# A language-model tower on eight cores: the embedding table loaded transposed, with the identity in the first load

**Trace summary.** How to read it: one execution, slowest core, us unless ns; L and a number is a source line. 1 busy time by engine, 2 the same in 40 slices (tenths; PEclk the granted TensorE clock), 3 DMA queues, 4 the chain that set the end, 5 groups by cost and what they waited for, 6 DMA issues and landing times.

```text
span 108.4 us, 3074 instructions; the slowest of 8 cores (105.2 to 108.4 us)
## 1 busy us (share of the span) xinstructions
PE 97.6 (90%) x924; PEld 58.3 (54%) x924; DVE 75.7 (70%) x255; ACT 67.1 (62%) x165; POOL 33.2 (31%) x44
## 2 busy tenths in 40 slices
PE   3939999999997997998999989999999999999960
PEld 1235879888864872354845544554543443454530
DVE  1372806865988989799989789984796885236760
ACT  4039776747977947794357877707568477758400
POOL 6551170002030055375707204430500021814630
PEclk9999999999999999999999999999999999999999
DMA  1879199940000000000000000000000000000011
GB/s 34 197 216 317 68 273 190 218 158 0 0 0 0 6 0 0 3 3 0 6 0 9 0 3 0 6 0 0 6 0 0 0 6 0 6 0 0 0 54 48
DMA packets 1760, 4.96 MB, mean 46 GB/s; under 512 B 208, under 2 KB 848, under 8 KB 1616
## 3 DMA queue, kind: packets, MB, share of 16 engines
q1 hardware_dynamic: 1744, 4.76, 16.7%
HBM read 4.50 MB, written 0.26 MB: 44 GB/s over the span
## 4 chain that ended last, share of the span: by engine, by line
PE 73%; issue 6%; DMA 5%; DVE 5%; POOL 3%; ACT 3%; POOLq 1%; SPq 0%; DVEq 0%; ACTq 0%
PE PS L399 70%; DMA sm<-in_small 5%; POOL rstd_u L1654 2%; DVE probs L1439 1%; PE PS L751 1%; POOLq L107 1%; POOL yacc L1711 1%; DVE g L1309 1%; ACT square L918 1%; DVE h_res L1377 1%; DVE ytmp L1549 1%; PE PS L427 1%; ACT gring L918 1%; ACT pre L918 1%; DVE xn L1568 0%
## 5 line engine op out<-in xcount | busy, mean ns | idle before, releaser
L918 ACT ACTIVATE gring<-PS,sm 128x512 f32<-128x512 f32 x36 | 23.1, 683 | 9.9 <-PE PS L399 9.8
L399 PE MATMUL PS<-gring,w_sb 128*64 128x512 f32 x72 | 18.7, 598 | 0.0
L399 PE MATMUL PS<-idle 128*128 128x512 f16 (+1 forms) x45 | 12.9, 422 | 1.9 <-DVE idle L1188 1.9
L399 PE MATMUL PS<-xs,w_hi 128*64 128x512 f16 x72 | 14.2, 384 | 0.3 <-ACT gring L918 0.2
L399 PE MATMUL PS<-xs,w_lo 128*64 128x512 f16 x72 | 14.0, 379 | 0.0
L1654 POOL TENSOR_TENSOR rstd_u<-ve_u,minus_half 128x1 f32<-128x1 f32 x4 | 3.0, 759 | 21.2 <-ACT square L918 21.2
L399 PEld LDWEIGHTS PS<-xs,w_hi 128*64 128x64 f16 x72 | 4.6, 108 | 8.1 <-issue 6.8
L1532 DVE COPY mb<-PS 128x512 f32<-128x512 f32 x7 | 4.7, 686 | 5.0 <-PE PS L399 5.0
L1439 DVE TENSOR_TENSOR probs<-PS,decays 128x512 f32<-128x512 f32 x12 | 7.8, 679 | 0.5 <-PE PS L399 0.5
L1701 POOL TENSOR_TENSOR probs<-probs,decays 128x512 f32<-128x512 f32 x4 | 5.2, 1295 | 9.5 <-ACT probs L918 9.5
L399 PEld LDWEIGHTS PS<-idle 128*128 128x128 f16 x45 | 4.6, 111 | 6.2 <-issue 4.3
(11 more groups left out here) (234 smaller groups left out, 234.4 us busy)
## 6 DMA issues: line engine op xcount, KB each, us to landing
w_raw<-in_w SPq DMA_DIRECT2D x2, 576.0 KB, 8.3
tw<-in_towerw SPq DMA_DIRECT2D x1, 608.0 KB, 8.0
w_sb<-in_w SPq DMA_DIRECT2D x1, 576.0 KB, 10.7
ids_sb<-in_ids SPq DMA_DIRECT2D x1, 512.0 KB, 8.9
wa<-in_attnw SPq DMA_DIRECT2D x1, 470.0 KB, 3.5
words_sb<-in_words SPq DMA_DIRECT2D x1, 320.0 KB, 3.3
tw<-in_towerw SPq DMA_DIRECT2D x1, 256.0 KB, 6.4
sm<-in_small SPq DMA_DIRECT2D x1, 255.5 KB, 5.5
```

The costliest lines, as they stand in the source:

```text
L399: return nc.tensor.matmul(o, lhsT, rhs, start=start, stop=stop, skip_group_check=True)
L918: return nc.scalar.activation(o, i, f, **kw)
```

**Old kernel.**

| | us |
|---|---|
| median of 2 runs (lowest, highest) | 109.78 (109.36, 110.2) |
| profiled execution, its own time | 109.97 |
| its span on the slowest core (core 4) | 108.4 |
| spans of cores 0 to 7 | 106.0, 106.4, 105.9, 105.3, 108.4, 105.5, 108.1, 105.2 |
| busy on core 4: PE, DVE, ACT, POOL | 97.6, 75.7, 67.1, 33.2 |
| loads on core 4, KB and us from issue to landing: words | 320.0, 3.3 |
| small | 255.5, 5.5 |
| towerw, first part | 256.0, 6.4 |

**Computes.**

```
V, C, D = (64, 8, 128)            # vocabulary, positions in a chunk, width
h = emb[chunks] + pos[None, None, :, :]
local = h + _mlp2(_ln(h, lln_g, lln_b), lw1, lb1, lw2, lb2)
summ = local.mean(axis=2) @ pool_w + pool_b
...                               # three rounds of messages between chunks
logits = _ln(combined, fln_g, fln_b) @ head_w
...
h = h + _L0_attn_ref(_layernorm(h, axis=-1), ...)   # lightning attention, 8 heads, bias b_proj
h = h + _L0_ffn_ref(_layernorm(h, axis=-1), ...)    # shared and top-2 routed experts, biases b1, b2
```

**Patch.**

`words` now holds the embedding and the positions transposed (64 + 8 columns, 128 rows of the width) and the 128 columns of the identity: 200 columns in place of 640. VectorE adds them by broadcast into `htab`, now already transposed, 4 blocks of two positions each. TensorE transposes these blocks into four PSUM regions (`word_row`), from which VectorE takes the statistics and normalizes. `table_rows_of_words` multiplies with the identity as the weights. `small` loses the identity, `b_proj`, `b1` and `b2` (296 columns in place of 511); the three bias pieces travel with `w2`, the last load (1239 columns in place of 1152), and their readers wait for it. The idle matmuls are 7, 6 and 1 in place of 8 and 4. The semaphores of the mask copies of the second half become one.

```
-S_ID, S_TB, S_COL, S_SLOPE, S_SCOL, S_BPROJ, S_B1, S_B2 = 0, 128, 143, 151, 159, 160, 224, 242
-S_DIFF, S_NEGC, S_END = 247, 383, 511
+S_TB, S_COL, S_SLOPE, S_SCOL, S_DIFF, S_NEGC, S_END = 0, 15, 23, 31, 32, 168, 296
+R_EMB, R_POS, R_ID, R_END = 0, 64, 72, 200
+L_W2, L_BPROJ, L_B1, L_B2, L_END = 0, 1152, 1216, 1234, 1239
...
-        ident = sm[:, S_ID:S_ID + P]
+        words_sb = sb("words_sb", [P, R_END])
+        ident = words_sb[:, R_ID:R_ID + P]
...
+        def weights_loaded(h, pr):
+
+            return (s("m_loaded1"), pr + 1) if h == 1 else (s(f"m_loaded0{pr}"), 1)
...
+        def word_row(k):
+            return PS[:, (7, 2)[k // 2], k % 2 * DT:(k % 2 + 1) * DT]
...
-            sp.dma_start(w2_sb[:, :, :].rearrange("p t n -> p (t n)"), w2).then_inc(s("ld_ffn"), 16)
+            sp.dma_start(late[:, :], w2).then_inc(s("ld_ffn"), 16)
...
             def table_rows_of_words(k):
 
-                mm(PS[:, local_bank(k // 2), k % 2 * P:(k % 2 + 1) * P], htab[:, k, :], ident, start=k % 2 == 0, stop=False)
+                mm(PS[:, local_bank(k // 2), k % 2 * P:(k % 2 + 1) * P], ident, htab[:, k, :], start=k % 2 == 0, stop=False)
 
             pe.wait_ge(s("idle_ready"), 1)
-            keep_warm(6, 8, 512, True)
-
-            pe.wait_ge(s("ld_small"), 16)
-            pe.wait_ge(s("htab_ready"), 2)
+            keep_warm(6, 7, 512, True)
+
+            pe.wait_ge(s("ld_words"), 16)
+            for k in range(4):
+                pe.wait_ge(s("htab_ready"), k // 2 + 1)
+                nc.tensor.transpose(word_row(k), htab[:, k, :], ident).then_inc(s("word_rows"), 1)
+            keep_warm(6, 6, 512, True)
+
             table_rows_of_words(0)
             table_rows_of_words(1)
-            keep_warm(6, 4, 512, True)
+            keep_warm(6, 1, 512, True)
...
+            act.wait_ge(s("ld_ffn"), 16)
             for t in range(NT1):
                 gelu(0, t)
...
-            table_rows = [htab[:, k, :] for k in range(4)]
+            table_rows = [word_row(k) for k in range(4)]
 
             def table_words(g):
-                tt(htab[:, 2 * g:2 * g + 2, :], words_sb[:, 0:1, :].broadcast_to([P, 2, DT]),
-                   words_sb[:, 1 + 2 * g:3 + 2 * g, :], ALU.add).then_inc(s("htab_ready"), 1)
+                tt(htab[:, 2 * g:2 * g + 2, :].rearrange("p k (h v) -> p (k h) v", v=VOCAB),
+                   words_sb[:, R_EMB:R_EMB + VOCAB].rearrange("p (o v) -> p o v", o=1).broadcast_to([P, 4, VOCAB]),
+                   words_sb[:, R_POS + 4 * g:R_POS + 4 * g + 4].rearrange("p (c o) -> p c o", o=1)
+                   .broadcast_to([P, 4, VOCAB]), ALU.add).then_inc(s("htab_ready"), 1)
...
-            dve.wait_ge(s("htab_ready"), 1)
+            dve.wait_ge(s("word_rows"), 2)
             stats_sums("t", table_rows, PAIRS[0])
-            dve.wait_ge(s("htab_ready"), 2)
+            dve.wait_ge(s("word_rows"), 4)
             stats_sums("t", table_rows, (2,))
...
-                v.tensor_scalar(xt[:, k, :], htab[:, k, :], mv["t"][:, k, 0:1], rstd["t"][:, k:k + 1],
+                v.tensor_scalar(xt[:, k, :], word_row(k), mv["t"][:, k, 0:1], rstd["t"][:, k:k + 1],
                                 ALU.subtract, ALU.mult).then_inc(s("xt_ready"), 1)
...
             def bias_rows(h):
+                pool.wait_ge(s("ld_ffn"), 16)
                 pool.wait_ge(s("a_h"), C2 * (h + 1))
```

More of the change, by code:

```diff
@@ L120, in build @@
         slope_col = sm[0:D, S_SCOL:S_SCOL + 1]
-        bproj_bc = sm[:, S_BPROJ:S_BPROJ + D]
-        b1_sb = sm[:, S_B1:S_B1 + NT1]
-        b2_sb = sm[:, S_B2:S_B2 + 1 + E // 2]
+        late = sb("late", [P, L_END])
+        w2_sb = late[:, L_W2:L_W2 + NT1 * D].rearrange("p (t n) -> p t n", n=D)
+        bproj_bc = late[:, L_BPROJ:L_BPROJ + D]
+        b1_sb = late[:, L_B1:L_B1 + NT1]
+        b2_sb = late[:, L_B2:L_B2 + 1 + E // 2]
         tw = sb("tw", [P, T_END])
@@ L130, in build @@
         w1_lo = sb("w1_lo", [P, NT1, P], F16)
-        w2_sb = sb("w2_sb", [P, NT1, D])
         minus_half = sb("minus_half", [P, POS])
@@ L147, in build @@
         onehot = sb("onehot", [P, POS, NCHUNK], F16)
-        words_sb = sb("words_sb", [P, 5, DT])
         htab = sb("htab", [P, 4, DT])
@@ L176, in build @@
         self_raw, nbr_raw, xg, hT_ub = (htab[:, k, :] for k in range(4))
-        g_bx = words_sb[:, 0:2, :].rearrange("p k n -> p (k n)")[:, 0:TAB]
+        g_bx = sb("g_bx", [P, TAB])[:, :]
         state_map, update_map = (lnT[:, k * TAB:(k + 1) * TAB] for k in range(2))
@@ L371, in _ @@
         def _(sp):
-            sp.dma_start(words_sb[:, :, :].rearrange("p k n -> p (k n)"), words).then_inc(s("ld_words"), 16)
+            sp.dma_start(words_sb[:, :], words).then_inc(s("ld_words"), 16)
             sp.dma_start(sm[:, :], small).then_inc(s("ld_small"), 16)
@@ L774, in c_weights @@
                 elif h == 0:
-                    pe.wait_ge(s(f"m_loaded0{pr - 1}"), 1)
+                    pe.wait_ge(*weights_loaded(0, pr - 1))
                 elif pr >= 2:
-                    pe.wait_ge(s(f"m_loaded1{pr - 2}"), 1)
+                    pe.wait_ge(*weights_loaded(1, pr - 2))
                 for c2 in range(C2):
@@ L1095, in c_weights_copy @@
                 act.wait_ge(s("mb_mm"), E // 2 * h + pr + 1)
-                a(mb[:, h, pr, :], PS[:, weight_bank(h, pr), :], ACT.Copy).then_inc(s(f"m_loaded{h}{pr}"), 1)
+                a(mb[:, h, pr, :], PS[:, weight_bank(h, pr), :], ACT.Copy).then_inc(weights_loaded(h, pr)[0], 1)
             def gelu(h, t):
@@ L1531, in c_weights_copy @@
                 dve.wait_ge(s("mb_mm"), E // 2 * h + pr + 1)
-                v.tensor_copy(mb[:, h, pr, :], PS[:, weight_bank(h, pr), :]).then_inc(s(f"m_loaded{h}{pr}"), 1)
+                v.tensor_copy(mb[:, h, pr, :], PS[:, weight_bank(h, pr), :]).then_inc(weights_loaded(h, pr)[0], 1)
             def use_unit(h, unit):
@@ L1536, in use_unit @@
                 b2, pr = b2_sb[:, unit:unit + 1], unit - 1
-                if unit > 0:
-                    dve.wait_ge(s(f"m_loaded{h}{pr}"), 1)
+                if unit == 0:
+                    dve.wait_ge(s("ld_ffn"), 16)
+                else:
+                    dve.wait_ge(*weights_loaded(h, pr))
                     if h == 1 and pr >= 2:
@@ L1834, in laid_out @@
     slope_col = np.repeat(np.concatenate([w["slopes"], w["slopes"]]), DH)[:, None]
-    words = np.concatenate([np.concatenate([t["emb"], t["emb"]], axis=0),
-                            np.repeat(t["pos"].reshape(4, 2, DT).transpose(1, 0, 2).reshape(2, 4 * DT), VOCAB, axis=0)],
-                           axis=1)
+    words = np.concatenate([t["emb"].T, t["pos"].T, np.eye(P, dtype=np.float32)], axis=1)
     arrays = {
         "words": words, "consts": shape_constants(),
-        "small": np.concatenate([np.eye(P, dtype=np.float32), tb, constant_columns(), every(w["slopes"]), slope_col,
-                                 every(w["b_proj"]), np.stack(b1t, axis=1), b2, distances()], axis=1),
+        "small": np.concatenate([tb, constant_columns(), every(w["slopes"]), slope_col, distances()], axis=1),
         "towerw": np.concatenate([t["lw1"], tiles(t["lw2"], 2), tiles(t["msg_w1"], 2), t["msg_w2"].T,
@@ L1846, in laid_out @@
         "attnw": np.concatenate([np.concatenate([attnw, attnw], axis=0), row_maps()], axis=1), "w1": np.concatenate(w1t, axis=1),
-        "w2": np.concatenate(w2t, axis=1),
+        "w2": np.concatenate([*w2t, every(w["b_proj"]), np.stack(b1t, axis=1), b2], axis=1),
     }
```

**Predicted.** The slowest core's start of the first tower layer was taken to set the end: 8.91 + 0.6 = 9.5 us, plus 97.0, gives 106.5, 1.9 under 108.4; from 109.78 that leaves 107.9 us, range 106.9 to 109.2.

**Outcome.** Faster: a run takes 1.2% less time than it did.

| | before | after |
|---|---|---|
| median, us | 109.6 (10 runs) | 108.13 (11 runs) |
| ratio, with its 95% interval | | 0.9878 (0.9854 to 0.9903) |
| profiled execution, its own time | 109.97 | 108.2 |
| spans of the cores, us | 105.2 to 108.4 | 106.2 to 106.7 |

The medians are 1.5 us apart; the ratio, which leaves the longest executions out, says 1.2%.

A forecast was written before the change was run, and what follows sets the result against it.

The forecast's parts named there:

- The cause: Before the first tower layer: late identity in small starts the layer at 11.39 us on core 4, 8.91 on core 5.
- the identity's new place: Identity in a first load of 100 KB: transposes no longer await small, worth up to 2.5 us to both slow cores.
- The added step: Four transposes ahead of the statistics, from 5.0 us: statistics 0.3 to 0.5 us later, layer 0.6 after 8.91.
- the sum: Slowest core: layer at 9.5 us plus 97.0 gives span 106.5, 1.9 less than 108.4; median 109.78 becomes 107.9.
- a condition with a price of up to 1 us: Six further idle matmuls fit beneath the normalization if TensorE reaches the high level by then; otherwise up to 1 us.
- The 0.1 us for reading PSUM: Statistics and normalization ahead of the layer: reading PSUM adds 0.1 us, part of the 0.6 us later layer start.
- the earlier `words`: First load, a third as large: in and added by 5.0 us, when the seventh idle matmul ends.
- the 97.0 of the sum: Everything after the layer's start has the same length on every core: 97.0 us on core 4, 96.6 by the other figures.
- The way to slower: Late small or words, ScalarE delaying first gelus, transposes and idle matmuls on cold TensorE: 110.8 us; over 2% slower 0.06.

**Why the prediction was right in its cause and too large in its sum.**

**The cause: the second load was late on some cores, and TensorE was at its low clock level behind it.** The metric is the slowest core. In the kernel before, the second load, `small`, held the identity and was used at 6.70 to 7.10 us on three cores and at 4.85 to 5.53 on the others. On core 4 TensorE stood still for 1.81 us before it, then ran four idle matmuls at the low clock level, and began the first tower layer at 11.39 us; on core 5 the layer began at 8.91. The prediction read this from the trace and said that the slow cores would come down to the others. They did: the layer now begins at 9.49 to 9.91 us, and spans of 105.2 to 108.4 us became 106.2 to 106.7. That the late identity makes the slow cores is shown from three sides. With only the identity moved into the first load, `words`, the kernel before took 107.83 to 108.5 us. With only the bias rows moved out of `small` it took 108.11. With these moved and 87 unused columns put in their place, `small` was late again on four cores and the kernel took 110.06.

The prediction did not look at core 1, the third core with a late load. It used `small` at 6.70 us, TensorE stood still for 1.41 us, and yet the layer began at 9.43 and the span was 106.4 us:

```profile
6.86 0.68 PE L399 MATMUL PS<-sm,htab 128*128 128x128 f32 x4 [1.41 <-DMA sm<-in_small]
7.38 1.03 PE L399 MATMUL PS<-idle 128*128 128x512 f16 x4
...
9.43 1.97 PE L399 MATMUL PS<-lnT,tw 128*128 128x256 f32 x8
```

Its four idle matmuls ran at the high level. On core 4 they did not:

```profile
8.24 1.91 PE L399 MATMUL PS<-idle 128*128 128x512 f16 x4
```

The load came 0.4 us later there and the layer 1.96 us later. Against core 0, whose `small` was in time and whose layer began at 9.12, the late load cost core 1 0.3 us, and core 4, with the low level on top, 2.3. No run changed the level alone, but the chain of core 4 runs through these matmuls. In the kernel with the unused columns it was the same: two cores with `small` at 6.89 and 7.17 us ran the four in 1.03 us and began the layer at 9.61 and 9.89, one with 7.04 needed 1.55 us and began at 10.77, one with 7.23 needed 1.91 us and began at 11.79.

**What the prediction did not see: either part of the change was enough.** It gave the whole gain to the identity's new place. From the kernel before, 43.5 KB less in the second load do as much: the load was then used by 5.16 us on every core in one profiled execution and by 5.71 in another, and the kernel took 108.11 us. In the changed kernel the place does matter: with the identity back in `small`, used at 5.67 us at the latest, it took 109.42 us. The statistics now wait for TensorE's transposes, and these for the identity. On one core TensorE stood still for 0.85 us before it and, at the high level, began the layer at 10.44 us, 0.95 later than the changed kernel's earliest cores; on another it stood for 0.74 us, ran its six idle matmuls at the low level and began at 11.44. In the kernel before, core 1 lost only 0.3 us by a standstill of 1.41, because most of it lay beneath the normalization.

**The added step, predicted with 0.6 us, measured.** The changed kernel turns the table on TensorE ahead of the statistics. The prediction had these transposes start at 5.0 us, behind the seventh idle matmul, the statistics 0.3 us later than on core 4 of before, and the layer at 9.5 us on every core. The transposes started at 4.81, the statistics at 5.55 on most cores (0.42 later than on core 4 of before), and the layer began at 9.49 to 9.91. The two fastest cores met the sum. What was too small is the cost of the low clock level on the slowest core, which the sum put at nothing and the prediction named beside it, as a condition with a price of up to 1 us. On core 7 the four transposes took 1.06 us where core 3 took 0.70, and the statistics began 0.14 later. Core 5, with the same late statistics but its six idle matmuls at the high level, began the layer at 9.64. On core 7 these six took 2.56 us in place of 1.46, held back the transposes of the normalized blocks until 8.73 us, and the layer began at 9.91: 0.15 us for the slower transposes and 0.27 for the idle matmuls. Most of their longer time lay beneath the normalization. The 0.1 us for reading PSUM, which the prediction took from no row, came out about so: the four normalizations took 1.40 us in place of 1.35, and a single one of the four statistics 0.27 in place of 0.26. The Trainium skill, TensorE: Matmul & The Clock Gate, section "Wait — 56ns, not 53.3ns?", gives 426.7 ns from start to start for 512 columns at the low level and 215.7 at the high one. The traces agree: at the low level eight idle matmuls took 3.57 us and seven 3.14, 0.43 apart, and at the high one six took 1.46 and four 1.03, 0.215 for each of the two.

**Where the earlier words went.** `words`, the first load, a third as large, was used 0.9 to 1.0 us earlier, yet nothing of it reached the end: the seven idle matmuls stood in front of the transposes. With five of them the changed kernel took 107.61 us, 0.5 less. As changed, the rebuilt table, 108.13 us, is no better than the kernel before with one group of rows moved, 108.11 us.

**The sum.** Predicted were 1.9 us less, 107.9; measured were 1.5 less, 108.13. The span on the slowest core came out at 106.7 where 106.5 was predicted. That is half of what is missing: the layer's start came 0.4 us later (9.91, not 9.5), and what follows it was 106.7 - 9.91 = 96.8 us long, 0.2 shorter than the 97.0 of the sum. The other half is the base: the prediction subtracted from the median of two runs, 109.78, and ten runs have it at 109.6.

**The way to slower** had three parts: a late load, ScalarE behind it, and idle matmuls at the low level. In the changed kernel `small` came by 5.35 us, and the first gelu began 0.77 us behind the layer on every core, so the first two cost nothing; the third cost the 0.27 us above. A late load and the low level together made the slow cores of the kernel before, and the second is real too: in the kernel before with the identity in the first load, a `small` at 6.65 us held the gelus back to 10.86 us, 4.21 later, which is the length of the exps and the table load.

**What stays open** is why the second load is late on some cores. It was used later than 6.6 us on some core where 255.5 KB stood behind 320 KB, with the bias rows or with unused columns in it, and, on one core, where 191.5 KB stood behind 384 KB. With 212 KB behind 320 KB, and with 148 KB behind 100 KB, as in the changed kernel, it was not. In the late ones the two loads hold 575.5 KB together, in the others 532 and 248 KB, so their sum fits better than the second load's own size. But it isn't the sum in a simple way: the changed kernel's two loads have 47% of the bytes of the kernel before with the bias rows moved, and its `small` is used at 4.04 to 5.35 us against 4.63 to 5.16. The width fits as well: in the late kernels a row of `small` has 511 or 383 columns, an odd number, in the others 424 or 296. Bytes and row width were never varied apart, so neither is excluded. Nor is it a property of certain cores: in other executions of the kernel before, core 0, 1 or 5 had the longest span, 109.3, 109.0 and 108.0 us. The Trainium skill, DMA: Bandwidth & Descriptors, section "Why a DMA increments its semaphore by 16 and not by 1", says that up to 16 engines carry a load, finish independently, and that only the last of them completes it. No run here shows the single engines; the spread over the cores would fit one late engine, but that is not shown.

Open is also why the clock level of TensorE behind a late load differs. The length of the standstill alone does not settle it: in the kernel with the unused columns a core stood still for 1.87 us and ran its four idle matmuls at the high level, while core 6 of the kernel before stood for 1.69 and ran them at the low one.

**What to carry to other kernels.**

Look at every core, not only at the slowest: when six cores of eight are 2 us shorter, compare the time at which each load is first used, and find what on the slowest core waits for the latest one. Keep what the first work needs in the first load, and take out of the second what is read much later; here moving three pieces of biases, 87 columns, was worth as much as rebuilding the table. Look also at a core on which the load is late and that is not slow: it shows what else is needed for the loss, here the low clock level. When a load comes earlier, shorten the idle matmuls in front of its use too, but those that carry TensorE through a wait can't be dropped untested: without three of them the layer's eight matmuls took 2.98 us in place of 1.97 on one core.

**What the runs showed of the hardware that was not expected.**

A second load of 255.5 KB was used between 4.85 and 7.10 us, and padded to the same size again between 5.11 and 7.23; with 43.5 KB less it was used between 4.63 and 5.16, and in another execution between 4.60 and 5.71. The effect is in the latest cores, not in the earliest.

With three idle matmuls less, of 512 columns each, in the kernel before, five of the eight cores had a granted clock of 0.90 to 0.92 between 9 and 26 us. Windows of core 1 of that kernel (stretch, its length, PE busy and count, granted clock, DMA share, GB/s):

```profile
0.00:9.00 9.00, 4.77 (x16) 0.99 0.65 164
9.00:26.00 17.00, 16.79 (x111) 0.90 0.72 179
26.00:109.00 83.00, 75.31 (x797) 0.99 0.02 5
```

TensorE was busy 16.79 of these 17 us. Cut finer, core 1 was granted 0.81 between 7 and 10 us, 0.50 between 10.0 and 11.5, 0.74 from there to 13.0, and 1.00 after: the fall lies at the layer's start, behind the stretch from which the idle matmuls were missing.

The granted clock does not show every stretch at the low level. On core 4 of the kernel before it is 1.00 between 7 and 9.9 us, although the four idle matmuls in it took 1.91 us, against 1.03 on core 1. The level is read from the matmuls' own durations.
